# Keys-only steps in an order of their own, three row buffers in turn, and decays stored by pair, partition, head

**Trace summary.** The page is one execution under the profiler, slowest core; times in us unless marked ns, Lnnn a source line. Parts: engine busy times, 40 slices in busy tenths (PEclk is TensorE's granted clock), DMA queues, the critical chain, the costliest instruction groups (busy, mean ns, idle before and its releaser), DMA issues.

```text
span 2354.8 us, 61496 instructions
## 1 busy us (share of the span) xinstructions
PE 2118.6 (90%) x23576; PEld 1360.6 (58%) x23576; DVE 1858.8 (79%) x2942; ACT 1537.9 (65%) x2881; POOL 960.7 (41%) x1312
## 2 busy tenths in 40 slices
PE   2478679999999999999999999999888889999998
PEld 2233246655665665565666556556555567777776
DVE  6876578989889888888988989988765476666665
ACT  3476657777777777777777777777656355555554
POOL 1004553825528255382653826538370112222222
PEclk9989899999999999999999999999999999999999
DMA  8646543242333324324333332433321110111100
GB/s 292 184 93 145 123 112 89 69 112 82 96 94 99 88 71 119 90 74 114 89 87 93 101 96 71 113 88 80 99 75 48 51 33 24 34 34 32 35 18 19
DMA packets 374258, 204.17 MB, mean 87 GB/s; under 512 B 304464, under 2 KB 329808, under 8 KB 372048
## 3 DMA queue, kind: packets, MB, share of 16 engines
q1 hardware_dynamic: 373968, 200.23, 30.9%
HBM read 128.06 MB, written 72.09 MB: 85 GB/s over the span
## 4 chain that ended last, share of the span: by engine, by line
PE 73%; ACT 12%; issue 6%; DVE 5%; DMA 2%; SPq 1%; POOL 0%; ACTq 0%; DVEq 0%; POOLq 0%
PE PS L1290 22%; PE PS L1304 14%; PE PS L1368 6%; PE PS L1383 5%; ACT XN L795 4%; PE PS L1529 4%; PE PS L1341 3%; ACT Y L772 3%; PE PS L1272 3%; PE PS L1458 3%; PE PS L1491 3%; PE PS L1519 2%; PE PS L1325 2%; PE PS L1332 2%; PE PS L1477 2%
## 5 line engine op out<-in xcount | busy, mean ns | idle before, releaser
L1030 DVE SCALAR_TENSOR_TENSOR Y<-PS,CW,Y 128x504 f32<-128x504 f32 (+2 forms) x1536 | 1115.4, 732 | 254.2 <-ACT Y L765 220.8
L765 ACT ACTIVATE Y<-PS,CW 128x512 f32<-128x512 f32 x512 | 396.0, 773 | 347.5 <-PE PS L1290 343.2
L1304 PE MATMUL PS<-WOS,XN 128*128 128x256 f16 x3072 | 379.1, 273 | 4.1 <-DVE XN L1045 3.1
L1304 PEld LDWEIGHTS PS<-WOS,XN 128*128 128x128 f16 x3072 | 301.1, 98 | 97.4 <-DVE XN L1045 6.5
L1290 PE MATMUL PS<-XK,WH 128*128 128x512 f16 x1024 | 308.6, 383 | 10.6 <-issue 8.5
L1290 PE MATMUL PS<-XV,WH 128*128 128x512 f16 x1024 | 310.3, 385 | 1.9 <-DMA XV<-XHD 1.9
L595 POOL TENSOR_SCALAR KD<-SCR 128x32 f32<-128x32 f32 x16 | 8.1, 507 | 723.0 <-DMA SCR<-PGD 723.0
L620 POOL TENSOR_TENSOR SCR<-SCR 128x31 f32<-128x31 f32 (+15 forms) x496 | 286.3, 577 | 38.8
L617 POOL TENSOR_TENSOR SCR<-SCR 128x31 f32<-128x31 f32 (+15 forms) x496 | 264.8, 534 | 38.9
L795 ACT ACTIVATE XN<-PS,KN 128x256 f32<-128x256 f32 x512 | 212.2, 465 | 16.3 <-PE PS L1304 16.3
L1045 DVE TENSOR_TENSOR XN<-Y,XN 128x512 f16<-128x512 f32 x256 | 202.7, 792 | 10.9 <-ACT Y L772 10.9
(11 more groups left out here) (143 smaller groups left out, 3205.4 us busy)
## 6 DMA issues: line engine op xcount, KB each, us to landing
PGD<-SCR SPq DMA_DIRECT2D x128, 256.0 KB, 2.1
SCR<-PGD SPq DMA_DIRECT2D x128, 256.0 KB, 3.2
EQD<-XN SPq DMA_DIRECT2D x32, 512.0 KB, 4.1
SCR<-EQD SPq DMA_DIRECT2D x128, 128.0 KB, 2.6
SCR<-QND SPq DMA_DIRECT2D x128, 128.0 KB, 3.1
SCR<-in_wall SPq DMA_DIRECT2D x8, 1024.0 KB, 6.6
SCR<-PGD SPq DMA_DIRECT2D x64, 128.0 KB, 2.8
ED<-SCR SPq DMA_DIRECT2D x16, 512.0 KB, 2.8
```

The costliest lines, as they stand in the source:

```text
L765: A_.activation(Y[:, b, :], PJ[b][:, :], ACT.Identity, scale=CW[:, h[1] % NH, cw0 + 3:cw0 + 4], bias=CW[:, h[1] % NH, cw0 + 4:cw0 + 5]).th ...
L1030: V_.scalar_tensor_tensor(yv[:, :, m:T], pv[:, :, 0:T - m], CW[:, h[1] % NH, cw0 + 3 - m:cw0 + 4 - m], yv[:, :, m:T], ALU.mult, ALU.add).t ...
L1304: ins = mm(VWB[:, E * i:E * i + E], VHL[:, vk, n, P * a:P * a + P], WOS[:, wk, 2 * (w[1] % NH) + n, :], start=(t == 0), stop=(t == 5))
```

**Starting point.**

- median of 3 runs: 2353.35 us (2348.67 to 2357.3)
- the profiled execution: 2356.54 us, its span 2354.8 us
- busy over the span: PE 90%, DVE 79%, ACT 65%, POOL 41%
- chain that ended last: PE 73%, ACT 12%, issue 6%, DVE 5%, DMA 2%
- granted TensorE clock, mean: 0.985 of full speed

**Task.**

```
q = l2norm(silu(causal_conv(x @ Wq)));  k = l2norm(silu(causal_conv(x @ Wk)));  v = silu(causal_conv(x @ Wv))
alpha = sigmoid(x @ Wa);  beta = sigmoid(x @ Wb)
def step(state, inp):
    qt, kt, vt, at, bt = inp
    state = state * at[:, :, None, None]
    err = vt - jnp.einsum('bhkv,bhk->bhv', state, kt)
    state = state + bt[:, :, None, None] * jnp.einsum('bhk,bhv->bhkv', kt, err)
    ot = jnp.einsum('bhkv,bhk->bhv', state, qt)
    return (state, ot)
out = lax.scan(step, state0, ...) @ Wo
```

**Modification.** The keys-only steps get a function of their own on each engine. PE does both projections first, then one decay unit, the query sums, the second decay unit and the grams. DVE convolves both halves of the same head one behind the other (before, the second half came at the start of the next step). ACT does all SiLUs and squares of the last head, then both taps, the query sums and all exponentials at the end. The two row buffers become three that the groups use in turn, on both sides; a group's rows are loaded eight steps before the keys' side needs them. `EQD` is laid out by pair, partition, head: a store writes 4 KB in one piece for each partition (before, 16 pieces of 256 bytes), a load reads four pieces of 256 bytes for each partition (before, one of 1 KB).

```diff
-        XV = sb("XV", [P, 4, GT], F16)
-        XK = sb("XK", [P, 4, GT], F16)
+        XT = sb("XT", [P, 3, 4, GT], F16)
...
-        EQD = dram("EQD", [G, P, NH, 256])
+        EQD = dram("EQD", [G, NP, P, NH * T])
...
-                sp.dma_start(EQD[g].rearrange("p h (a t) -> p h a t", t=T)[:, :, p, :], EQB[s]).then_inc(S[f"st_eq{s}"], 16)
+                sp.dma_start(EQD[g, p], EQB[s].rearrange("p h t -> p (h t)")).then_inc(S[f"st_eq{s}"], 16)
...
-                sp.dma_start(EQM[s], EQD[ds(g + off // NH, 1), :, off % NH, :].rearrange("o p x -> (o p) x")).then_inc(S[f"ld_eq{s}"], 16)
...
+                sp.dma_start(EQM[s].rearrange("p (a t) -> p a t", a=NP),
+                             EQD[g + off // NH, :, :, T * (off % NH):T * (off % NH) + T].rearrange("a p t -> p a t")).then_inc(S[f"ld_eq{s}"], 16)
+
+            def load_rows(g):
+                if g >= 3:
+                    for b in (0, 1):
+                        sp.wait_ge(S[f"proj{b}"], at(NH * (g - 2)))
+                        sp.nop(nofuse=True)
+                sp.dma_start(XT[:, g % 3], XHD[g]).then_inc(S[f"ld_xt{g % 3}"], 16)
...
-                if exists(k1) and k1[1] % NH == 0:
-                    load_xk(k1)
+                if k[1] % NH == 8 and k[0] + k[1] // NH + 1 < G:
+                    load_rows(k[0] + k[1] // NH + 1)
...
+            def keys_step(k):      # ACT
+                kp = back(k)
+                if exists(kp):
+                    silu_kq(kp, 2)
+                    squares(kp)
+                    silu_kq(kp, 3)
+                tap(k, 2)
+                tap(k, 3)
+                if exists(kp):
+                    query_sums(kp)
+                for n in units_of(None, k):
+                    exponents(n)
...
+            def keys_step(k):      # DVE
+                for b in (2, 3):
+                    for m in (1, 2, 3):
+                        conv(k, b, m)
+                ahead = units_of(None, (k[0], k[1] + 1)) if k[1] + 1 < len(AT_STEP) else range(0)
+                for n in ahead[:1]:
+                    decay_rows(n)
+                if exists(back(k)):
+                    decayed_grams(back(k))
+                for n in ahead[1:]:
+                    decay_rows(n)
...
             def step(v, k):        # DVE
...
-                if exists(back(k)):
+                if exists(back(k)) and not begins(v):
                     for m in (1, 2, 3):
                         conv(back(k), 3, m)
...
+            def project(h, b):
+
+                g = h[0] + h[1] // NH
+                pe.wait_ge(S[f"ld_xt{g % 3}"], at(16 * (g // 3) + 16))
...
+            def keys_step(k):      # PE
+                units = units_of(None, k)
+                project(k, 2)
+                project(k, 3)
+                for n in units[:1]:
+                    decays(n)
+                chain_free(None, k)
+                if exists(back(k)):
+                    query_sums(back(k))
+                for n in units[1:]:
+                    decays(n)
+                if exists(back(k)):
+                    grams(None, k)
```

More of the change, by code:

```diff
@@ L136, in build @@
         VW = XN[:, 1]
-        ZG = XV[:, :, :].rearrange("p c t -> p (c t)").bitcast(F32).rearrange("p (n h) -> p n h", h=32)
+        XTF = XT[:, 1].rearrange("p c t -> p (c t)").bitcast(F32)
+        ZG = XT[:, 1].rearrange("p c t -> p (c t)").bitcast(F32).rearrange("p (n h) -> p n h", h=32)
         LA = M[:, :, :, :].rearrange("p k a t -> p (k a t)").rearrange("p (n h) -> p n h", h=NH)
@@ L141, in build @@
         BET = VBF[:, 0:512]
-        XVF = XV[:, :, :].rearrange("p c t -> p (c t)").bitcast(F32)
         WRAW = [KQ[:, :, :, :].rearrange("p s k t -> p (s k t)"), XP[:, :, :, :].rearrange("p s a e -> p (s a e)")]
@@ L175, in build @@
         VBS = [VB, scr(4096, 1152).rearrange("p (n g d) -> p n g d", g=2, d=9)]
-        VTS = [XVF[:, 512 * n:512 * n + 512].rearrange("p (b c) -> p b c", c=CD) for n in range(2)]
+        VTS = [XTF[:, 512 * n:512 * n + 512].rearrange("p (b c) -> p b c", c=CD) for n in range(2)]
         QT = [KQ[:, n] for n in range(2)]
@@ L199, in build @@
         owned = {
-            "sync": """ld_x0 ld_x1 st_xh0 st_xh1 st_eq0 st_eq1 st_be ld_xv ld_xk ld_eq0 ld_eq1 ld_pv0 ld_pv1 ld_en0 ld_en1 ld_t0 ld_t1
+            "sync": """ld_x0 ld_x1 st_xh0 st_xh1 st_eq0 st_eq1 st_be ld_xt0 ld_xt1 ld_xt2 ld_eq0 ld_eq1 ld_pv0 ld_pv1 ld_en0 ld_en1 ld_t0 ld_t1
                        st_pg0 st_pg1 st_qs0 st_qs1 ld_lp ld_bl ld_ql st_le ld_xa st_x1 ld_y0 ld_y1 ld_y2 ld_kg0 ld_kg1 ld_vt0 ld_vt1 st_out0 st_out1 st_out2""",
@@ L318, in _ @@
                     sp.wait_ge(S["st_xh0"], at(16))
-                    sp.dma_start(XK[:, :, :], XHD[0]).then_inc(S["ld_xk"], 16)
+                    sp.dma_start(XT[:, 0], XHD[0]).then_inc(S["ld_xt0"], 16)
                 if g == 4:
@@ L460, in _ @@
             stored_eq(NP)
-            sp.dma_start(XV[:, :, :], XHD[0]).then_inc(S["ld_xv"], 16)
             load_eq((0, 0))
@@ L489, in step @@
                         load_gram(v1)
-                        if v1[1] % NH == 0:
-                            load_xv(v1)
                     if v[1] % NH == 1 and after(v, NH):
@@ L809, in query_sums @@
                 A_.activation(QS[s], psQ, ACT.Copy).then_inc(S["qs_ev"], 1)
+            def keys_step(k):
[10 more added lines that the diff above has]
+                    exponents(n)
             def step(v, k):
-                w, kp = (None if v is None else back(v)), back(k)
+                if v is None:
+                    keys_step(k)
+                    return
+                w, kp = back(v), back(k)
                 if begins(v):
@@ L838, in step @@
                     silu_v(v, 1)
-                units = units_of(v, k)
-                for n in units[:1]:
-                    exponents(n)
                 if exists(k):
                     tap(k, 3)
-                for n in units[1:]:
-                    exponents(n)
             schedule(act, step)
@@ L1070, in residual @@
                     V_.tensor_tensor(xv, AC[n][:, :].rearrange("p (a e) -> p a e", e=E), xv, ALU.add).then_inc(S["xa_done"], 1)
+            def keys_step(k):
[9 more added lines that the diff above has]
+                    decay_rows(n)
+                if k[1] == 14:
+                    lane_scales((0, 0))
+                if k[1] == 2:
+                    ternary_scales()
+                if k[1] in (3, 5):
+                    ternary(0, k[1] // 4)
+                if k[1] in (15, 17):
+                    ternary(1, k[1] // 16)
             def step(v, k):
+                if v is None:
+                    keys_step(k)
+                    return
                 if exists(v):
@@ L1095, in step @@
                     lane_scales(back(k, 14))
[L1097 to L1106, removed]
             schedule(dve, step)
@@ L1280, in _ @@
             pe.wait_ge(S["zeroed"], 2)
-            def project(h, b, xb, loaded):
-                pe.wait_ge(S[loaded], groups(h, 16, 16))
+            def project(h, b):
+                g = h[0] + h[1] // NH
+                pe.wait_ge(S[f"ld_xt{g % 3}"], at(16 * (g // 3) + 16))
                 pe.wait_ge(S[f"conv{b}"], heads(h, 3))
@@ L1289, in project @@
                     for wt, xi in ((WH, c), (WH, 2 + c), (WL, c)):
-                        ins = mm(PJ[b][:, :], wt[:, c, w0:w0 + P], xb[:, xi, :], start=(n == 0), stop=(n == 5))
+                        ins = mm(PJ[b][:, :], wt[:, c, w0:w0 + P], XT[:, g % 3, xi, :], start=(n == 0), stop=(n == 5))
                         n += 1
@@ L1384, in grams @@
                 ins.then_inc(S["gr_mm"], 1)
+            def keys_step(k):
[11 more added lines that the diff above has]
+                    grams(None, k)
             def step(v, k):
+                if v is None:
+                    keys_step(k)
+                    return
                 if begins(v):
                     pe.wait_ge(S["dec_exp"], at(UNITS))
-                units = units_of(v, k)
                 w = None if v is None else back(v)
                 if exists(v):
-                    project(v, 0, XV, "ld_xv")
+                    project(v, 0)
                 if exists(w):
@@ L1397, in step @@
                     off_diagonal(v)
-                if exists(back(k)) and v is not None:
+                if exists(back(k)):
                     query_sums(back(k))
@@ L1401, in step @@
                     diagonal(v)
-                    project(v, 1, XV, "ld_xv")
+                    project(v, 1)
                 if exists(w):
@@ L1417, in step @@
                 if exists(k):
-                    project(k, 3, XK, "ld_xk")
-                for n in units[1:]:
-                    decays(n)
+                    project(k, 3)
             schedule(pe, step)
```

**After the run.** Change in run time: -2.3%.

| | before | after |
|---|---|---|
| median | 2351.07 us (4 runs, 2348.67 to 2357.3) | 2297.13 us (4 runs, 2293.36 to 2300.59) |
| ratio | | 0.9766, 95% interval 0.974 to 0.9792 |
| the profiled execution's span | 2354.8 us | 2294.8 us |
| granted clock, mean | 0.985 | 0.993 |

What follows compares the result with a forecast made beforehand. The prediction held that no engine bounds the keys-only steps, whose engines wait for each other, and that PE or ACT would bind afterwards. Its terms, 29 + 7 + 8 - 2 = 42 us less, led to 2311 us, range 2298 to 2332.

Steps and rivals of the forecast that it cites:

- The ring: Keys-only steps: PE, ACT and DVE wait for each other; DVE stands 1.88 us for a tap, PE 2.58 for squares.
- the length of a two-unit step: Keys-only steps with two decay units: from about 12 us to 9.4 each, 11 steps times 2.6 is 29 us.
- The one-unit steps: Six keys-only steps with one decay unit: perhaps 1.2 us gained each, 7 us.
- The wait for the keys' rows: Before the seventeenth head's projection: the 8.53 us wait for the keys' row buffer goes with three buffers, 8 us.
- The steps with both sides: PE is busy 29.45 of 30 us there, so smaller load pieces and absent buffer waits should move nothing.
- The wait for the first inverse: The 8.73 us wait hangs on stores and loads the change leaves; arriving sooner may lengthen it by 2 us.
- its way to a slower kernel: Values wait for GpSimd's first batch, and 256-byte loads hold each of 128 heads 0.4 us: 2362 us; chance slower 0.03.
- The smaller pieces in the loads: Decay loads in 256-byte pieces: should move nothing; in the slower case they hold up each of 128 heads by 0.4 us.

**Why the forecast had the mechanism right and its size too small.**

**What the change did, and the main cause.** The medians fell by 53.9 us, from 2351.07 to 2297.13. In the profiled executions, which lie 60.0 us apart, the first values start 54.1 us sooner; the loop gives 11.3 us more, and the part behind it takes 5.6 back, so that the near equality of 53.9 and 54.1 is in part luck. The main cause is the order of the keys-only steps on the three engines: put alone on the kernel before, it took the kernel to 2324.19 us beside 2358.08 and brought the first inverse on TensorE, with which the first values start, forward by 39.9 us. A step with two decay units fell from 12.05 us to 8.76 in the mean of steps 6 to 14.

**The ring, forecast rightly.** The forecast said that TensorE, VectorE and ScalarE wait for each other and that decays would fill TensorE's wait for the squares. TensorE's idle time in the stage fell from 49.2 to 13.9 us, and the 37.1 us that it stood before the query sums went to 1.4. What it did not see is that the three orders only work together. TensorE's alone made the kernel slower (2404.24 us beside 2358.78), as TensorE stood 65.9 us for a convolution that VectorE did a step late. With VectorE's added it was 2348.09 us, as ScalarE's tap stood behind a copy that waited for TensorE.

**The failing step: the length of a two-unit step.** The forecast took TensorE's busy share in one 30 us window (24.85 us), made it 9.9 us a step and 9.0 at full clock, and put 9.4 us for the new step, a gain of 2.6. Measured were 12.05 before and 8.76 after in the mean (most steps 8.57, one of them 12.4), a gain of 3.3. TensorE's step of after, all at full clock, is two projections of 1.3 us, two decay units of 2.15, query sums of 0.4 and grams of 1.1, 8.4 in all; these durations stand in the trace of before too, and to add them up would have given the floor. The busy share gave too much, as half clock had stretched it, and the mean clock of 0.91 took only 0.9 us of that out: 9.0 is 0.4 above the 8.57 measured. The other 0.4 us was for waiting that did not stay: from 210 to 240 us of after TensorE is busy 30.00 of 30 us. Steps 6 to 16 with the wait for the rows were to give 29 + 8 = 37 us; from VectorE's convolution of step 6 to that of step 17, 138.3 us became 96.0, a gain of 42.3.

**The clock.** In the stage the granted clock rose from 0.90 (time at 1.2 GHz in between) to 1.00, 2.4 GHz throughout, because TensorE no longer stood still for 2.6 us in each step. Ten idle-filling matmuls in each step of the kernel before, with the order untouched, gave 2347.73 us beside 2358.78 and a step of 11.09 us for 12.05: the clock by itself is worth 0.96 us of the 3.3 us a step. The Trainium skill, page "TensorE: Matmul & The Clock Gate", section "HAM oscillation — how this bites in real kernels", describes a kernel that falls back to the slow clock in every tile of its loop, as it waits for a transfer in each. The trace agrees in kind, with waits for another engine: a decay matmul took 713 ns in the mean before, 603 after, and 607 with the fillers.

**The one-unit steps.** The forecast gave them 1.2 us each, 7 in all. From step 0 to step 6 57.8 us became 46.5, 1.9 each, 11.3 in all. The same ring with less work in it was held by its waits even more; the term was mis-sized.

**The wait for the keys' rows.** It was to give 8 us, and the 8.5 us wait is gone. Three row buffers alone gave 0.9937 (0.9912 to 0.9963), only 5.2 us of it at the first inverse. The forecast added the whole wait to the ring's gain, but in the old order it had stood in place of one 2.58 us wait for the squares, and that one comes back when the long one goes. In the new order, where nothing waits for the squares, three buffers for two bring the first inverse from 277.8 to 268.7 us, 9.1 sooner (old layout in both).

**The steps with both sides: a wrong statement.** "Should move nothing" was wrong by 11 us. The loop took 1529.8 us before, 1519.2 with the row buffers alone, 1528.2 with the order alone and 1518.5 after. So most of the gain goes with the row buffers. At the border where the last group's values start, the keys' side has ended and TensorE has nothing else to do. There the kernel before waits for the values' rows:

```profile
1693.41 1.09 PE L1368 MATMUL PS<-XN,M 64*64 64x256 f32 x16 [1.55 <-ACT XN L795]
1696.43 1.03 PE L1290 MATMUL PS<-XV,WH 128*128 128x512 f16 x2 [1.93 <-DMA XV<-XHD]
```

That head took 13.2 us, and 9.6 in after. At two other places, where the keys' side went on to a new group, a head took 14.0 and 13.2 us and takes 12.3 in after; that the waits of the old loads held the queue there is an inference. A window inside a group, 29.45 of 30 us busy, could not show it; some 3 us of the 11 are stretches at half clock near the loop's end that were there in before and in fewer places in after.

**The wait for the first inverse.** The forecast added 2 us to its 8.7; it is 9.1. But what stands behind it changed, and the forecast had this as its way to a slower kernel only: GpSimd's first batch. In before it had 34 us of slack, in after none (254 us, its end, and the store are 0.1 us apart). With 10.9 us more work in the batch, before stayed at 1.0008 (0.9993 to 1.0023) and after went from 2300.95 to 2309.47 us. Most of the keys-only steps are as short as TensorE allows, but the first values start only when this batch has ended. Of the 54.1 us, 22.1 are the sooner start of the batch, the gain of the steps ahead of it, and 34.0 are its slack, now used up; the batch itself took 3.9 us longer (66.0 for 62.1), and the way from the store to the first inverse 1.9 less.

**The smaller pieces in the loads** cost nothing that can be measured: the layout alone gave 0.9992 (0.997 to 1.0013). It relieves the queue that issues the transfers (two stores, 5.1 us before, 1.3 after), and with the old layout put back into the kernel after the first inverse came 5.1 us later, at 0.9758 (0.9723 to 0.9793) of before as a whole.

**What stays open.** What follows the loop took 500.0 to 500.2 us in six of the profiled executions and 504 to 509 in the others, of kernels that don't differ there, with more stretches at half clock in the latter. Which of the two a kernel gets was not traced to a cause. In the profiled executions it took back 5.6 us of the 54.1 and 11.3 us ahead of it, which leaves their 60 us; the medians differ by 54.

**What to carry to other kernels.**

When engines in lockstep wait for each other, reorder all of them or none: one engine's better order can cost more than the whole gain. To find the new step's length, add up the instructions of one step for each engine at full clock, not its share of a window with waits in it. Then look for the work that has slack now (here an inverse on GpSimd, 34 us) and ask whether the gain will use it up; a run with that work made longer, in both kernels, answers it.

**What the runs showed that was not expected.**

- Ten matmuls whose result nobody reads, in each of the keys-only steps, made the kernel before faster by 0.5% (0.9949, 0.9929 to 0.9969).
- TensorE's new order alone cost 1.8%, with the stage's granted clock at 0.84 where before had 0.90: waits cost twice, by themselves and by the clock of what follows.
- Two powers of 128x32 values on GpSimd take 10.85 us; one takes 5.45 us, nearly three times the 1.9 us of a product of 128x1024 values on the same engine. It is the last operation of the batch that sets the start of the values.
